# Attention sums of a graph network: denominators in column groups of TensorE, gathers one group ahead

### What does this kernel compute?

```python
q  = (x @ Wq).reshape(n, H, DQK)
wk = relu(feat @ k_w1 + k_b1) @ k_w2 + k_b2          # wv alike
k  = wk * sum_s sh[:, s:s+1] * (x[src] @ Cqk[:, s, :])  # v alike, with Cv
attn  = einsum('ehd,ehd->eh', q[dst], k)
ex    = exp(attn - segment_max(attn, dst)[dst])
denom = segment_sum(ex, dst)
upd   = segment_sum(v * (ex / (denom[dst] + 1e-16))[..., None], dst)
out   = batchnorm(x @ W_self + upd.reshape(n, OV) @ W_out)
```

### What was edited?

The columns of the heads are interleaved (column d*8 + h in place of h*16 + d) by permuting weights on the way in, so that the first 32 columns of a turned tile of exponentials hold every head four times. Only these 32 columns are copied to `et`, and the four tiles' denominator products go to the four groups of 32 columns of TensorE, tile t to PSUM partitions 32t to 32t+31. ScalarE then empties four blocks of 32 partitions by 128 columns into `sums`, whose other denominator entries stay zero; GpSimd's additions keep their shape, and `layer2` adds up the four groups with a scale of 8/32. GpSimd issues the gather of a group one group earlier. TensorE turns the rows of group g+2 in `body(g)` ahead of the sums, instead of those of g+1 at the start of the body.

```diff
-        et = ph.sb("et", [P, TG, HD])
+        et = ph.sb("et", [P, TG, COLG])                      # COLG = 32
...
             def empty_den(p):
-                nc.scalar.copy(sums[p][:, 1], b_wv_den[:].rearrange("p (t c) -> p t c", t=TG)).then_inc(sum_sb, 1)
+                for t in range(TG):
+                    mine = slice(t * COLG, (t + 1) * COLG)
+                    nc.scalar.copy(sums[p][mine, 1, t, :], b_wv_den[mine, t * P:(t + 1) * P]).then_inc(sum_sb, 1)
...
-                    nc.scalar.copy(et[:], b_wv_den[:].rearrange("p (t c) -> p t c", t=TG)).then_inc(vt_sb, 1)
+                    nc.scalar.copy(et[:], b_wv_den[:].rearrange("p (t c) -> p t c", t=TG)[:, :, 0:COLG]).then_inc(vt_sb, 1)
...
             gather(4, 2, 0, False)
             fade(0, 0)
+            gather(5, 2, 1, False)
             add(0, 0)
             fade(1, 1)
-            gather(5, 2, 1, False)
-            with pool.Fori(0, G // 2 - 3) as n:
+            gather(6, 3, 0, False)
+            with pool.Fori(0, G // 2 - 4) as n:
                 add(2 * n + 1, 1)
                 fade(2 * n + 2, 0)
-                gather(2 * n + 6, n + 3, 0, False)
+                gather(2 * n + 7, n + 3, 1, False)
                 add(2 * n + 2, 0)
                 fade(2 * n + 3, 1)
-                gather(2 * n + 7, n + 3, 1, False)
+                gather(2 * n + 8, n + 4, 0, False)
...
             def body(g, n, p, next, front, back):          # TensorE
                 q = 1 - p
-                if next:
-                    prepare(*after(g, n, p))
                 if front:
                     split_product(b_k, "L2_Cqk", g, p, True).then_inc(k_ps, 1)
...
                 if next:
                     pick_q(*after(g, n, p))
+                if has_two(g):
+                    prepare(*in_two(g, n, p))
                 if back:
...
                     for t in range(TG):
-                        mm = nc.tensor.matmul(b_wv_den[:, t * P:(t + 1) * P], et[:, t, :], onehot[q][:, t, :],
-                                              start=True, stop=True)
+                        mm = nc.tensor.matmul(b_wv_den[t * COLG:(t + 1) * COLG, t * P:(t + 1) * P], et[:, t, :],
+                                              onehot[q][:, t, :], start=True, stop=True)
```

More of the change, by code:

```diff
@@ L43 @@
 HD = H * DH
+COLG = 32
 EPS = 1e-5
@@ L130, in setup @@
         zeros = ph.sb("zeros", [P, 2 * D])
-        split = ph.sem("split")
+        split, headed = ph.sem("split"), ph.sem("headed")
+        head = ph.sb("head", [P, H])
         rest = ph.sb("rest", [P, HB, D])
@@ L244, in _ @@
             pool.memset(sb["ident"][:], 0.0).then_inc(ident_zero, 1)
-            pool.memset(sb["head_sum"][:], 1.0).then_inc(ident_zero, 1)
             pool.memset(sb["ones"][:], 1.0).then_inc(consts, 1)
@@ L250, in _ @@
             pool.memset(sb["L0_rest"][:], 0.0).then_inc(zeroed, 1)
-            pool.wait_ge(ident_zero, 2)
+            pool.wait_ge(ident_zero, 1)
             pool.affine_select(out=sb["ident"][:], in_=sb["ident"][:], compare_op=ALU.not_equal, fill=1.0,
                                base=0, pattern=[[-1, P]], channel_multiplier=1).then_inc(ident_done, 1)
[L255 to L260, removed]
             pool.memset(sb["acc"][:], 0.0).then_inc(cleared, 1)
@@ L375, in _ @@
             dve.tensor_copy(dst_f[:], sb["dst_i"][:]).then_inc(dst_float, 1)
+            dve.wait_ge(ident_done, 1)
+            dve.tensor_reduce(head[:], sb["ident"][:].rearrange("p (d h) -> p h d", h=H), AX_X, ALU.add).then_inc(headed, 1)
+            dve.wait_ge(headed, 1)
+            nc.vector.tensor_copy(sb["head_sum"][:].rearrange("p (d h) -> p d h", h=H),
+                                  head[:].unsqueeze(1).to_broadcast([P, DH, H]))
             dve.wait_ge(zeroed, 3)
@@ L946, in layer2 @@
         acc, den = sb["acc_den"][:, 0, :], sb["acc_den"][:, 1, :]
-        one_per_head = sb["head_sum"][:].rearrange("p (h d) -> p h d", d=DH)[:, :, 0]
+        one_per_head = sb["head_sum"][:, 0:H]
         @block.tensor
@@ L1012, in _ @@
             dve.wait_ge(den_done, 1)
-            dve.tensor_scalar(flat, den_ps[:, 0:HB * H], 1.0 / DH, 1e-16, ALU.mult, ALU.add).then_inc(shifted, 1)
+            dve.tensor_scalar(flat, den_ps[:, 0:HB * H], H / COLG, 1e-16, ALU.mult, ALU.add).then_inc(shifted, 1)
             dve.wait_ge(shifted, 1)
@@ L1021, in _ @@
                 n = b - a
[L1022 to L1025, removed]
+                dve.tensor_tensor(weighted[q % 2][:, 0:n, :].rearrange("p b (d h) -> p b d h", h=H),
+                                  row_ps[q % 2][:, 0:n * P].rearrange("p (b d h) -> p b d h", d=DH, h=H),
+                                  rec[:, a:b, :].unsqueeze(2).to_broadcast([P, n, DH, H]), ALU.mult).then_inc(divided, 1)
                 if q >= 2:
@@ L1158, in attention_loop @@
         STEPS = 1 + TG
+        COPIES = 1 + TG
         pool_go, pe_go = ph.sem("pool_go"), ph.sem("pe_go")
@@ L1314, in _ @@
             stage_idx(1, 1)
+            act.wait_ge(dve_set, 6)
             run_rounds(act, first, body)
@@ L1345, in add @@
                 bases = window_bases(nc, mybir.EngineType.Pool, sb, TG * g)
-                pool.wait_ge(sum_sb, 2 * (g + 1))
+                pool.wait_ge(sum_sb, COPIES * (g + 1))
                 pool.wait_ge(low_ready, KC * (min(g + 4, G) if isinstance(g, int) else g + 4))
@@ L1362, in _ @@
             fade(0, 0)
+            gather(5, 2, 1, False)
             add(0, 0)
             fade(1, 1)
-            gather(5, 2, 1, False)
-            with pool.Fori(0, G // 2 - 3) as n:
+            gather(6, 3, 0, False)
+            with pool.Fori(0, G // 2 - 4) as n:
                 add(2 * n + 1, 1)
                 fade(2 * n + 2, 0)
-                gather(2 * n + 6, n + 3, 0, False)
+                gather(2 * n + 7, n + 3, 1, False)
                 add(2 * n + 2, 0)
                 fade(2 * n + 3, 1)
-                gather(2 * n + 7, n + 3, 1, False)
-            for g in range(G - 5, G - 1):
+                gather(2 * n + 8, n + 4, 0, False)
+            add(G - 7, 1)
+            fade(G - 6, 0)
+            gather(G - 1, G // 2 - 1, 1, False)
+            for g in range(G - 6, G - 1):
                 add(g, g % 2)
@@ L1467, in body @@
                     elif back:
-                        pe.wait_ge(sum_sb, 2 * (g - 1))
+                        pe.wait_ge(sum_sb, COPIES * (g - 1))
                         pe.sem_inc(pe_go, 1)
@@ L1511, in first @@
                 pick_q(g, n, p)
+                prepare(*after(g, n, p))
             run_rounds(pe, first, body)
@@ L1520, in _ @@
             dve.memset(zero[:], 0.0).then_inc(dve_set, 1)
+            for p in two:
+                dve.memset(sums[p][:, 1], 0.0).then_inc(dve_set, 1)
             def backward(t, n):
@@ L1622, in first @@
                 make_pick(*after(g, n, p))
-            dve.wait_ge(dve_set, 4)
+            dve.wait_ge(dve_set, 6)
             run_rounds(dve, first, body)
@@ L1926 @@
             arrays[short] = value
+    for name in ("L2_Cqk", "L2_Cv", "L2_k_w2", "L2_v_w2", "L2_k_b2", "L2_v_b2", "L2_Wq"):
+        v = arrays[name]
+        arrays[name] = v.reshape(v.shape[:-1] + (H, DH)).swapaxes(-1, -2).reshape(v.shape)
+    arrays["L2_W_out"] = arrays["L2_W_out"].reshape(H, DH, D).swapaxes(0, 1).reshape(HD, D)
     arrays = {k: np.ascontiguousarray(v) for k, v in arrays.items()}
```

### What does the profiler show before the change?

One profiled execution on the slowest core, in us unless ns is written; L12 is line 12 of the kernel. 1 busy time (PEld: TensorE's weight loads), 2 busy tenths in 40 slices (PEclk: granted clock), 3 DMA queues, 4 the chain that ended last, 5 costly groups with the idle time before them and its releaser, 6 DMA issues. The chain is left out here.

```text
span 5040.0 us, 94426 instructions
## 1 busy us (share of the span) xinstructions
PE 4392.2 (87%) x21874; PEld 3156.7 (63%) x21874; DVE 4018.1 (80%) x9258; ACT 2577.5 (51%) x5924; POOL 2436.9 (48%) x2662
## 2 busy tenths in 40 slices
PE   4787869789999999999999999999998677777777
PEld 1222244467777777777777777777777566666665
DVE  8999955489999999999999999999994455555554
ACT  3777730067777777777777777777773100000000
POOL 2000000045555555555555555555552477777774
PEclk9999969699999999999999999999997555555555
DMA  3112108288787877777787778877782344444442
GB/s 83 77 76 95 83 26 328 82 187 180 175 178 178 179 179 179 181 178 178 180 182 179 179 181 180 180 181 178 178 180 50 81 102 103 103 103 104 103 101 63
DMA packets 576584, 719.35 MB, mean 143 GB/s; under 512 B 204518, under 2 KB 338726, under 8 KB 572582
## 3 DMA queue, kind: packets, MB, share of 16 engines
q1 hardware_dynamic: 517846, 634.65, 50.7%
q0 software_dynamic: 52288, 81.11, 7.9%
q10 hardware_dynamic: 6352, 2.48, 0.2%
HBM read 663.58 MB, written 54.36 MB: 142 GB/s over the span
## 5 line engine op out<-in xcount | busy, mean ns | idle before, releaser
L1352 POOL TENSOR_TENSOR acc_den<-acc_den,attn_sums 128x256 f32 x808 | 746.7, 924 | 768.8 <-DVE attn_z_hi L1553 606.1
L1325 POOL DMA_INDIRECT attn_rows<-x_twice,attn_idx x808 | 844.7, 1045 | 331.1 <-issue 283.2
L1696 POOL DMA_INDIRECT msg_rows<-a_rows,msg_idx x808 | 775.6, 960 | 366.0 <-issue 238.0
L1544 DVE TENSOR_TENSOR attn_z<-attn_xt,attn_sh 128x512 f32<-128x512 f32 x1010 | 681.2, 691 | 135.3 <-ACT attn_xt L1243 112.9
L1266 ACT CAST attn_z_hi<-attn_z 128x512 fp32r<-128x512 f32 x1010 | 607.1, 622 | 205.8 <-DVE attn_z L1544 201.8
L1734 PE MATMUL msg_at_dst<-msg_bwin,msg_pick 128*128 128x64 f32 x1616 | 397.6, 428 | 267.3 <-DVE msg_pick L1760 221.6
L1734 PEld LDWEIGHTS msg_at_dst<-msg_bwin,msg_pick 128*128 128x128 f32 x1616 | 359.8, 328 | 347.8 <-DVE msg_pick L1760 268.1
L1674 ACT ACTIVATE msg_msg<-msg_pre 128x256 f32<-128x256 f32 x202 | 84.2, 417 | 938.2 <-DVE msg_pre L1775 938.2
L1550 DVE TENSOR_TENSOR attn_z_lo<-attn_z,attn_z_hi 128x512 fp32r<-128x512 f32 x808 | 558.4, 691 | 1.0 <-ACT attn_z_hi L1266 0.9
L1354 POOL MEMSET acc_den<- 128x6656 f32 x1 | 5.6, 5644 | 961.6 <-POOLq L90 961.6
L481 DVE TENSOR_SCALAR count_key_hot<-key_iota,key_tab 128x400 bf16<-128x400 f16 x1395 | 447.8, 321 | 0.1
(11 more groups left out here) (294 smaller groups left out, 10682.5 us busy)
## 6 DMA issues: line engine op xcount, KB each, us to landing
attn_sh<-in_edge_sh SPq DMA_DIRECT2D x404, 640.0 KB, 8.1
attn_dst<-dst_scaled SPq DMA_DIRECT2D x202, 256.0 KB
attn_qwin<-q_rows SPq DMA_DIRECT2D x808, 64.0 KB, 7.8
attn_mask<-dst_step SPq DMA_DIRECT2D x202, 256.0 KB
msg_dst<-dst_scaled SPq DMA_DIRECT2D x202, 256.0 KB, 3.2
counts<-chunk SPq DMA_DIRECT2D x15, 3100.0 KB, 9.7
chunk_late<-counts SPq DMA_DIRECT2D x15, 3100.0 KB, 10.4
attn_feat<-in_edge_feat SPq DMA_DIRECT2D x404, 64.0 KB
```

Of the source, the lines that this page charges most:

```text
L1325: pool.indirect_dma_start(rows[p][:, t, :], None, dram["x_twice"], bass.IndirectOffsetOnAxis(ap=idx[p][:, t:t + 1], axis=0)).then_inc(rows ...
L1352: pool.tensor_tensor(window, window, sums[p][:, :, t, :], ALU.add).then_inc(added, 1)
L1544: dve.tensor_tensor(z[:, c % 2, :], xt[p][:], sh[p][:, c, :], ALU.mult).then_inc(z_ready, 1)
L1696: pool.indirect_dma_start(rows[p][:, t, :], None, dram["a_rows"], bass.IndirectOffsetOnAxis(ap=idx[p][:, t:t + 1], axis=0)).then_inc(rows_ ...
```

### How fast was the old version?

| | before |
|---|---|
| time, median of 3 | 5042.17 us |
| profiled execution, its time and its span | 5041.71 us, 5040.0 us |
| TensorE busy | 4392.2 us (87%) |
| VectorE busy | 4018.1 us (80%) |
| ScalarE busy | 2577.5 us (51%) |
| GpSimd busy | 2436.9 us (48%) |
| DMA, mean | 143 GB/s |

### Did it help?

The kernel now needs 2.0% less time.

The changed kernel takes 4938.8 us (median of 8 runs, 4935.13 to 4945.31) against 5039.54 us before (8 runs): ratio 0.980, 95% interval 0.979 to 0.9811. About 101 us are gained. The profiled execution after has a span of 4934.9 us, 105.1 us less than the 5040.0 us before.

The account below looks back on a forecast made before the run. TensorE was taken to set the attention loop's pace, VectorE close behind. 0.4 + 0.13 - 0.05, about 0.5 us a group times 202, is 101 us: likeliest 4941 us, range 4880 to 4995.

Parts of the forecast that it names:

- The products in column groups save 0.4 us a group: Attention loop, TensorE: a group's four denominator products, 0.90 us, become 0.3 us plus 0.2 us switching; 0.4 us saved.
- The 0.2 us in it for switching the array there and back: TensorE around the denominator products: an estimated 0.2 us a group for switching into column groups and back.
- The earlier gathers give back a wait of 0.13 us a group: TensorE's transposes: their wait for gathered rows, 9.5 us over 72 groups, goes away; 0.13 us a group gained.
- Rows turned ahead of the sums only let VectorE follow: Attention loop: rows turned earlier reach VectorE earlier, easing its 0.47 us wait a group; no separate term in the sum.
- Four small copies cost 0.05 us a group: ScalarE empties the denominators in four copies instead of one; hidden-layer products wait for that bank, charged 0.05 us.
- VectorE follows to 13.2 to 13.3 us: Attention loop: VectorE, with about 0.9 us idle a group, can follow to about 13.2 to 13.3 us a group.
- The case named for a slower kernel: Column groups do not overlap: products stay 0.9 us, switching adds 0.2, copies 0.2; about 5095 us; chance of slower 0.05.

### Why the time was right and the reasons were not

The time was forecast at 4941 us and measured at 4938.8. That it came so close is luck: the sum behind it was wrong in its largest term, which gave nothing, and put at nothing a term that gave half the gain. It was also rounded: 0.4 + 0.13 - 0.05 is 0.48 us a group, or 97 us, where 101 was forecast. The loop gained 0.56 us a group, 112 us in the profiled executions, of which about 7 us were lost again in the set-up and in the layers behind the loop.

**The main cause.** The gain is the work of the earlier gathers and of the earlier transposes together, not of the column groups. With the gathers alone moved one group earlier the kernel took 4984.79 us, 57 us below the 5042.07 us of the kernel before on the same chip. With gathers and transposes both moved and the denominators as before it took 4928.58 us, 112 us below the 5040.55 us of the kernel before on its chip, which is a further 55 us. Before, a loop of two groups set the pace: rows land, TensorE turns them, VectorE splits them, GpSimd adds, fades and issues the gather of the group after the next, and 7.2 us after its last issue the rows land; 27.61 us in the trace, 13.8 us a group. Early gathers cut that loop: TensorE's wait for rows, 9.5 us in 1000 us before, was gone. The way of the loop through VectorE and GpSimd is read from the trace; the place of the gathers is the part of it that a run moved. What stood next was VectorE waiting for turned rows that came behind TensorE's sums (16.5 us of idle time in 1000 us with the gathers alone moved); the transposes ahead of the sums take that away. Now VectorE sets the pace at about 13.3 us a group: with 0.266 us taken off one of its operations, which leaves out a part of the low halves, the kernel took 4886.42 us, 52.4 us less, where 202 times 0.266 is 53.7; in the profiles 46 us of it lie in the loop.

**The products in column groups save 0.4 us a group.** This term made four fifths of the forecast. Its size was right: TensorE saves 0.45 us a group. The 0.2 us in it for switching the array there and back stood on no row; the runs show about 0.10 us on the way in, and no more than 0.35 us for the products and the way out together. What failed is the step from there to the time. With the column groups alone the kernel took 5047.75 us against 5040.55, ratio 1.0013, and TensorE's wait for gathered rows in 1000 us grew from 9.5 to 39.9 us. TensorE was taken as what bounds the loop because it was busy for 196.44 of 200 us. It was on the loop that set the pace only with its transposes. "TensorEngine Tiling (Array Packing)" of the Trainium skill says under Key Properties that a change of tiling mode drains TensorE; the trace agrees, as the numerators ahead of the column groups last 0.10 us longer to the next start (0.99 against 0.89). "Perfetto Trace Analysis" of the Trainium skill warns under Identifying the Most-Contended Engine that the busy share of matmuls is not a good measure of how close TensorE is to its roofline; the trace agrees, as with the same products and only gathers and transposes moved TensorE did 75 groups in 1000 us, 4% more than the 72 before, at 199.56 busy us of 200 against 196.44, 1.6% more.

**The earlier gathers give back a wait of 0.13 us a group.** They gave 57 us, 0.28 us a group. The wait showed less than half of what its cause cost, as the loop ran on through other engines before it came back to TensorE. The period of a group without such a wait was already in the timeline: from the first k product at 2504.44 to the next at 2518.01, 13.57 us, against a mean of 13.9; 0.3 us was to be read there.

**Rows turned ahead of the sums only let VectorE follow.** They were given no gain of their own. With the gathers early they were worth 55 us; without them they cost 204 us (5246.0 against 5042.07 us): TensorE then stood at the transposes with the sums behind them, 76.1 us in 1000 us against 9.5, and its granted clock read 0.96 in that stretch, against 1.00.

**Four small copies cost 0.05 us a group.** The place was right and the size too small. On TensorE they cost 0.24 us (1.73 against 1.49 us for the stretch up to v), and in time 16 us or 0.08 us a group: with one copy of the whole bank, which also takes in what else the bank holds, the kernel took 4922.48 us. "TensorEngine Tiling (Array Packing)" of the Trainium skill says under PSUM Bottleneck that tiling makes TensorE faster but not the emptying of PSUM, which may become the bottleneck; the trace agrees as far as four copies of 32 partitions took 1.09 us where one of 128 took 0.59, and TensorE waited for the last one.

**VectorE follows to 13.2 to 13.3 us.** It went to about 13.3. The idle time named for it, its wait for copied rows of 0.47 us a group, is what went: 41.6 us in 1000 us before, 7.8 after. By itself that makes 13.4 out of 13.9; the rest of the step to 13.2 or 13.3 stood on no row. That VectorE's limit lies about where TensorE's sum had put the period is the luck in the number.

**The case named for a slower kernel**, column groups that do not overlap, did not come: the eight products took 0.35 us to the next start, 0.90 before. What it would have cost was not run; with gathers and transposes moved, full-width products and one copy the kernel took 4928.58 us, no more than with column groups.

Still open: whether column groups and one copy gain anything over full-width products. 4922.48 us with both and 4928.58 us with full-width products have overlapping intervals (ratios of 0.9754 to 0.9787 and 0.9765 to 0.9797). Column groups with only the gathers early were not run, and how much of the 204 us is the clock's is open.

### What carries over to other kernels?

An engine that is busy 98% of a stretch need not set its pace; look for a small wait that comes back, here 0.13 us a group for a DMA, and follow it round to itself: what landed, who used it, who issued the next one. If the loop closes in whole periods, only what lies on it counts. When several moves come together, run each alone and all but one: here the column groups alone were worth nothing, the early transposes alone cost 4%, and the same transposes together with early gathers gave half the gain.

### What was not expected of the hardware?

Eight passes of 128x32 in four column groups took 0.35 us to the next start, less than half of the 0.90 us of eight full-width ones, in spite of the switch of the array. And a ScalarE copy of 32 partitions by 128 columns took 0.255 us, where one of 128 partitions by 128 columns (`et`) took 0.272: a quarter of the partitions saves almost nothing, so cutting one copy in four by partitions nearly doubles its time (1.09 against 0.59 us for the same columns).

A wait can cost more than itself. With the early transposes alone, TensorE's granted clock fell from 2.4 to 1.2 GHz at 13 of the waits for rows between 2000 and 2500 us, all of them of 2.1 to 2.7 us, and after one of 2.46 us the sums right behind took 3.22 us to the next start, 1.79 in the kernel before.
